# A 3x3 convolution by row transforms: sums of product pairs accumulated in PSUM on a seed from ScalarE

## Chip, cores and metric

The kernel runs on one core of a Trainium2 chip. The metric is device microseconds (us) of one execution.

## The reference

```python
def _L0_conv_ref(x, weight):      # 3x3, padding 1, by FFT
    ...
def _gn(v, G=32, eps=1e-5):
    B_, C_, H_, W_ = v.shape
    g = v.reshape(B_, G, C_ // G, H_, W_)
    m = jnp.mean(g, axis=(2, 3, 4), keepdims=True)
    s = jnp.var(g, axis=(2, 3, 4), keepdims=True)
    return ((g - m) / jnp.sqrt(s + eps)).reshape(v.shape)
...
x = x + _L0_conv_ref(_gn(x), L0_conv_weight)
```

x is 32 images x 256 channels x 64 x 64 in float32, the weight 256 x 256 x 3 x 3: a group normalisation over 32 groups, a 3x3 convolution and a residual sum.

## The kernel before

An image is worked in two halves of 32 rows (u = 2i and 2i+1), the channels in two blocks of 128 partitions. The convolution is done over rows in a transformed form: four output rows come from six row combinations of the input (`transform`) with six combined weights, in three pairs (k = 0, 1, 2). So an image has six steps s (k = s mod 3). In a step TensorE makes, for both output blocks c, two products of 128 x 512 (b = 0, 1), 18 matmuls each: three taps, two input blocks, and three parts of a float32 product (high x high, high x low, low x high in float16). The products of c lie in a PSUM bank pair; there are three such sets, taken in turn by `q_set(k, c) = (2k + c) % 3`.

For k = 0 and 1 the sum and the difference of the two products are added to the output rows, which are made in place in `xbuf`; for k = 2 each product goes to one row of four.

The engines run their own programs in written order and are tied by semaphores:

- SyncE loads images and stores finished halves.
- TensorE: `product_set(c=0)`, `product_set(c=1)` for each step, and a small matmul for the mean (after s = 2) and for the variance (after s = 3) of the next image.
- ScalarE: `copy_first` copies the first product out of PSUM (for k = 1 twice, with two scales); `high_part` rounds the transformed rows to float16 for the step two ahead; `normalise` the second half at s = 0, and the first half of the next image at s = 3; `add_up` (s = 1) and `square_up` (s = 2 and s = 3) for the next image's statistics.
- VectorE: in a step `gather(c=0)`, `transform` for two steps ahead, `gather(c=1)`, `low_part` (what `high_part` rounded off). `gather` makes sum and difference of a pair (`sumdiff`) from the second product in PSUM and the copied first, and adds them to `xbuf`. At s = 3 `centre` stands ahead of it, `variance` and `make_gain` behind.

## Time and profile before

| what | value |
|---|---|
| median of 3 runs | 3055.8 us (3055.54 to 3056.25) |
| profiled execution | span 3054.3 us |
| mean granted TensorE clock | 0.995 of full speed |
| busy: TensorE, VectorE, ScalarE | 3005.8, 2475.6, 1394.3 us |
| moved by DMA | 271.02 MB, mean 89 GB/s |

The span runs from the first to the last instruction of the profiled execution. Busy times are sums over an engine's instructions; TensorE's overlap each other, so a busy TensorE isn't one at its peak. Whether an engine's wait costs anything is read from the chain that ended last and from who waits for whom.

### The profile page before, as it was taken

To read this page: it belongs to the slowest core of one execution; us is meant where nothing else is said; L and a number is where in the kernel's file an instruction comes from. 1 tells how busy PE (TensorE), PEld (TensorE's weight loads), DVE (VectorE), ACT (ScalarE), POOL (GpSimd) and SP (SyncE) were. 2 spreads that over 40 slices of the span, in tenths; PEclk is the share of its full clock that TensorE was granted. 3 is DMA by queue.
4 is the path that set the end of the run, shared out by engine and by line. 5 is a ranking of instruction groups with operands and counts; after the bars stand their busy time and mean duration, and the time that the engine had idled before them with its cause. 6 is when DMAs were issued, how large, how long until landed. Compare 5 with 4: busy or idle time off the path is not lost.

```text
span 3054.3 us, 35859 instructions
## 1 busy us (share of the span) xinstructions
PE 3005.8 (98%) x13988; PEld 1374.1 (45%) x13988; DVE 2475.6 (81%) x2081; ACT 1394.3 (46%) x1160; POOL 1.7 (0%) x10
## 2 busy tenths in 40 slices
PE   4999999999999999999999999999999999999999
PEld 2444444444444444444444444444444444444444
DVE  8878878788887788787888877887878878778876
ACT  5454444544444544445444445444454444554441
POOL 0000000000000000000000000000000000000000
PEclk7999999999999999999999999999999999999999
DMA  3122122122121221222222212212122122122111
GB/s 139 71 97 110 69 96 99 65 110 100 65 110 69 96 110 69 96 84 80 110 84 80 110 64 101 110 64 101 74 91 110 73 92 108 57 110 108 57 55 55
DMA packets 37168, 271.02 MB, mean 89 GB/s; under 512 B 4128, under 2 KB 4128, under 8 KB 4128
## 3 DMA queue, kind: packets, MB, share of 16 engines
q1 hardware_dynamic: 37152, 270.81, 23.0%
q8 instruction: 10, 0.16, 0.0%
q14 instruction: 6, 0.05, 0.0%
HBM read 136.58 MB, written 134.22 MB: 89 GB/s over the span
## 4 chain that ended last, share of the span: by engine, by line
PE 98%; DVE 1%; ACT 1%; DMA 0%; issue 0%; DVEq 0%; SPq 0%
PE prod L333 98%; ACT junk L212 0%; DMA xbuf<-in_L_conv_weight_dram 0%; ACT xn L234 0%; PE stat L342 0%; PE stat L347 0%; DVE xbuf L536 0%; DVE wmax L521 0%; DVE w_row L549 0%; PE prod L369 0%; DVE v_lo L463 0%; DVE diff L436 0%; ACT v_hi L245 0%; DVE sumdiff L549 0%; DVE u_lo L541 0%; DVE xbuf L553 0%
## 5 line engine op out<-in xcount | busy, mean ns | idle before, releaser
L333 PE MATMUL prod<-v_hi,u_hi 128*128 128x504 f16 (+1 forms) x4608 | 1750.4, 380 | 17.7 <-DVE v_lo L463 17.7
L333 PE MATMUL prod<-v_hi,u_lo 128*128 128x504 f16 (+1 forms) x4608 | 1750.4, 380 | 0.0
L333 PE MATMUL prod<-v_lo,u_hi 128*128 128x504 f16 (+1 forms) x4608 | 1750.4, 380 | 0.0
L333 PEld LDWEIGHTS prod<-v_hi,u_hi 128*128 128x128 f16 x4608 | 456.3, 99 | 555.8 <-issue 18.9
L245 ACT ACTIVATE v_hi<-vrow 128x2048 f16<-128x2048 f32 x192 | 366.3, 1908 | 735.7 <-DVE vrow L452 536.5
L333 PEld LDWEIGHTS prod<-v_hi,u_lo 128*128 128x128 f16 x4608 | 451.1, 98 | 545.6 <-issue 1.4
L333 PEld LDWEIGHTS prod<-v_lo,u_hi 128*128 128x128 f16 x4608 | 451.1, 98 | 538.0 <-issue 1.1
L480 DVE SCALAR_TENSOR_TENSOR sumdiff<-prod,unsc,first 128x512 f32<-128x512 f32 x256 | 191.7, 749 | 492.1 <-ACT first L260 276.3
L463 DVE TENSOR_TENSOR v_lo<-vrow,v_hi 128x2048 f16<-128x2048 f32 x192 | 439.1, 2287 | 41.7 <-ACT v_hi L245 41.7
L258 ACT ACTIVATE first<-prod,unsc 128x512 f32<-128x512 f32 x256 | 174.7, 682 | 645.8 <-PE prod L333 645.8
L487 DVE TENSOR_TENSOR xbuf<-xbuf,sumdiff 128x2048 f32<-128x2048 f32 x128 | 293.3, 2292 | 4.4
L444 DVE TENSOR_TENSOR diff<-xn 128x4096 f32<-128x4096 f32 x64 | 282.6, 4416 | 0.0
L212 ACT ACTIVATE junk<-xbuf,negmean 128x4096 f16<-128x4096 f32 x64 | 237.0, 3703 | 76.6 <-DVE negmean L385 76.6
L234 ACT ACTIVATE xn<-xbuf,shift,gain 128x2048 f32<-128x2048 f32 x128 | 263.2, 2080 | 0.0
L206 ACT ACTIVATE junk<-xbuf 128x4096 f16<-128x4096 f32 x64 | 231.0, 3610 | 15.8 <-DMA xbuf<-in_x_dram 12.3
L482 DVE SCALAR_TENSOR_TENSOR sumdiff<-prod,unsc,first 128x512 f32<-128x512 f32 x256 | 190.0, 742 | 0.0
L490 DVE TENSOR_TENSOR xbuf<-xbuf,sumdiff 128x1024 f32<-128x1024 f32 x128 | 156.8, 1225 | 4.4
L491 DVE SCALAR_TENSOR_TENSOR xbuf<-sumdiff,xbuf 128x1024 f32<-128x1024 f32 x128 | 156.0, 1219 | 0.0
L436 DVE SCALAR_TENSOR_TENSOR diff<-xn 128x2048 f32<-128x2048 f32 x64 | 146.2, 2285 | 3.3 <-ACT xn L237 3.3
L457 DVE SCALAR_TENSOR_TENSOR vrow<-diff 128x2048 f32<-128x2048 f32 x64 | 146.2, 2284 | 0.0
L495 DVE SCALAR_TENSOR_TENSOR xbuf<-prod,unsc,xbuf 128x512 f32<-128x512 f32 x128 | 95.6, 747 | 9.0 <-PE prod L333 9.0
L497 DVE SCALAR_TENSOR_TENSOR xbuf<-prod,unsc,xbuf 128x512 f32<-128x512 f32 x128 | 95.1, 743 | 0.0
(56 smaller groups left out, 629.3 us busy)
## 6 DMA issues: line engine op xcount, KB each, us to landing
xbuf<-in_x_dram SPq DMA_DIRECT2D x128, 1024.0 KB, 6.4
out_dram<-xbuf SPq DMA_DIRECT2D x128, 1024.0 KB, 3.9
xbuf<-in_L_conv_weight_dram SPq DMA_DIRECT2D x2, 1152.0 KB, 6.3
```

Source lines behind the costliest of these rows:

```text
L206: nc.scalar.activation(junk[:, :, :], xbuf[:, par, :, c, :], ACT.Copy, accum_out=sums[:, 0, c:c + 1]).then_inc(sums_ready, 1)
L212: nc.scalar.activation(junk[:, :, :], xbuf[:, par, :, c, :], ACT.Square, bias=negmean[:, c:c + 1], accum_out=sums[:, 1, c:c + 1]).then_inc ...
L234: ins = nc.scalar.activation(xn[:, 1:HALF + 1, c, :], rows, ACT.Identity, bias=shift[:, c:c + 1], scale=gain[:, c:c + 1])
L245: nc.scalar.activation(v_hi[:, k].rearrange("p t j c w -> p (t j c w)"), vrow[:, :, :, :, :].rearrange("p t j c w -> p (t j c w)"), ACT.Co ...
L258: ins = nc.scalar.activation(first[:, c, 0, :], bank, ACT.Copy, scale=unsc[:, 0, c:c + 1])
L333: ins = nc.tensor.matmul(bank[:, :, o0:o1], u[:, j, col:col + P], v[:, k, :, b, ci, o0 + kw - 1:o1 + kw - 1], start=(n == 0), stop=(n == 3 ...
L444: nc.vector.tensor_tensor(diff[:, :, :, :, :].rearrange("p t r c w -> p (t r c w)"), flat[:, 2 * R:(HALF + 2) * R], flat[:, 0:HALF * R], A ...
L463: nc.vector.tensor_tensor(lo, vrow[:, :, :, :, :].rearrange("p t j c w -> p (t j c w)"), hi, ALU.subtract).then_inc(v_ready, 1)
L480: nc.vector.scalar_tensor_tensor(sumdiff[:, c, :, 0, :], m[1], pos, f[0], ALU.mult, ALU.add)
L482: nc.vector.scalar_tensor_tensor(sumdiff[:, c, :, 1, :], m[1], neg if k == 0 else neg2, f[k], ALU.mult, ALU.add).then_inc(set_read, 1)
L487: nc.vector.tensor_tensor(x2, x2, both, ALU.add).then_inc(rows_added, 1)
L490: nc.vector.tensor_tensor(x2[:, :, 0, :], x2[:, :, 0, :], sd, ALU.add)
```

## The change

The pair's sum is no longer made by VectorE. TensorE makes the first product of both c, then the second of both; the second is accumulated on its bank, into which ScalarE has copied the first (`seed`), with no matmul that resets the bank (`fresh` false). `prime` writes each such bank once at the start. Right behind the seed ScalarE writes `twice`, the first product times two (four for k = 1). When the second product is complete, ScalarE copies the sum to `sumdiff` (`copy_sum`), and VectorE makes the difference as `twice` minus the sum (minus twice the sum for k = 1) from SBUF alone. Products of k = 2 (`ends`) stay as they were. New semaphores: `started`, `seeded`, `summed`, `ends_done`, `sums_copied`, `diff_made`; `set_read` now counts the k = 2 gathers alone.

```diff
@@ -63,7 +63,7 @@
-        first = sb("first", [P, CH, 2, NPIX], f32)
+        twice = sb("twice", [P, CH, TILES, W], f32)
...
@@ -239,27 +243,30 @@
                                                    scale=gain[:, c:c + 1])
                 ins.then_inc(norm_ready, 1)
-            def high_part(g, k):
-                wait_all(act, (vrow_ready, g + 1), (products_done, 2 * g - 4))
+            def high_part(g, k, freed=()):
+                wait_all(act, (vrow_ready, g + 1), *freed)
                 nc.scalar.activation(v_hi[:, k].rearrange("p t j c w -> p (t j c w)"),
                                      vrow[:, :, :, :, :].rearrange("p t j c w -> p (t j c w)"),
                                      ACT.Copy).then_inc(v_hi_ready, 1)
-            def copy_first(u, k, c):
-                q = 6 * u + 2 * k + c
-                if k == 2:
-                    return
-                bank = prod[:, q_set(k, c), 0, :]
-                wait_all(act, (products_done, q + 1), (set_read, q - 3 if k == 0 else q - 1))
-                ins = nc.scalar.activation(first[:, c, 0, :], bank, ACT.Copy, scale=unsc[:, 0, c:c + 1])
-                if k == 1:
-                    ins = nc.scalar.activation(first[:, c, 1, :], bank, ACT.Copy,
-                                               scale=unsc[:, 1, c:c + 1])
-                ins.then_inc(first_ready, 1)
+            def seed(u, k, c):
+                n = 4 * u + 2 * k + c
+                a, b = (prod[:, q_set(k, c), m, :] for m in range(2))
+                wait_all(act, (started, n + 1), (diff_made, n - 1))
+                nc.scalar.activation(b, a, ACT.Copy).then_inc(seeded, 1)
+                nc.scalar.activation(twice[:, c, :, :].rearrange("p t w -> p (t w)"), a, ACT.Copy,
+                                     scale=unsc[:, 1 + k, c:c + 1])
+            def copy_sum(u, k, c):
+                n = 4 * u + 2 * k + c
+                b = prod[:, q_set(k, c), 1, :].rearrange("p (t w) -> p t w", w=W)
+                wait_all(act, (summed, n + 1), (fours_added if k == 0 else rows_added,
+                                                2 * u + c - 1 if k == 0 else 2 * u + c + 1))
+                nc.scalar.activation(sumdiff[:, c, :, 0, :], b, ACT.Copy,
+                                     scale=unsc[:, 0, c:c + 1]).then_inc(sums_copied, 1)
             def high_weights(n, j, src, factor):
                 if n < 4:
...
@@ -269,12 +276,18 @@
             def image(i, par, last=False):
                 for s in range(6):
                     u, k, g = 2 * i + s // 3, s % 3, 6 * i + s
-                    copy_first(u, k, 0)
+                    if k < 2:
+                        seed(u, k, 0)
+                        seed(u, k, 1)
                     if s == 3 and not last:
                         square_up(i + 1, 1 - par, 1)
-                    copy_first(u, k, 1)
+                    if k < 2:
+                        copy_sum(u, k, 0)
                     if not (last and s >= 4):
-                        high_part(g + 2, (k + 2) % 3)
+                        used = (summed, 4 * u + 2 * k) if k else (ends_done, 2 * u)
+                        high_part(g + 2, (k + 2) % 3, (used,))
+                    if k < 2:
+                        copy_sum(u, k, 1)
                     if s == 0:
                         normalise(i, par, 1)
                     if not last:
...
@@ -313,28 +326,54 @@
         @block.tensor
         def _(pe):
-            def product_set(i, s, c, wait_weights=False):
-                q = 12 * i + 2 * s + c
-                k = s % 3
+            def product(k, b, c, fresh):
+                bank = prod[:, q_set(k, c), b, :].rearrange("p (t w) -> p t w", w=W)
+                n = 0
+                for kw in (1, 0, 2):
+                    o0, o1 = max(0, 1 - kw), W - max(0, kw - 1)
+                    for ci in range(CH):
+                        col = (kw * CH + ci) * C + c * P
+                        for u, v in ((u_hi, v_hi), (u_hi, v_lo), (u_lo, v_hi)):
+                            ins = nc.tensor.matmul(bank[:, :, o0:o1], u[:, PAIRS[k][b], col:col + P],
+                                                   v[:, k, :, b, ci, o0 + kw - 1:o1 + kw - 1],
+                                                   start=(fresh and n == 0), stop=(n == 3 * KW * CH - 1),
+                                                   skip_group_check=True)
+                            n += 1
+                return ins
+            def prime():
+                pe.wait_ge(u_ready, 2)
+                for set_ in range(SETS):
+                    nc.tensor.matmul(prod[:, set_, 1, :], u_hi[:, 1, 0:P], u_hi[:, 1, 0:NPIX], start=True,
+                                     stop=True, skip_group_check=True)
+            def pair(i, s, wait_weights=False):
+                k, u = s % 3, 2 * i + s // 3
                 if wait_weights:
                     pe.wait_ge(u_ready, 2 * (k + 1))
-                wait_all(pe, (v_ready, 6 * i + s + 1 if c == 0 else 0), (set_read, q - SETS + 1))
-                for b, j in enumerate(PAIRS[k]):
-                    bank = prod[:, q_set(k, c), b, :].rearrange("p (t w) -> p t w", w=W)
-                    n = 0
-                    for kw in (1, 0, 2):
-                        o0, o1 = max(0, 1 - kw), W - max(0, kw - 1)
-                        for ci in range(CH):
-                            col = (kw * CH + ci) * C + c * P
-                            for u, v in ((u_hi, v_hi), (u_hi, v_lo), (u_lo, v_hi)):
-                                ins = nc.tensor.matmul(bank[:, :, o0:o1], u[:, j, col:col + P],
-                                                       v[:, k, :, b, ci, o0 + kw - 1:o1 + kw - 1],
-                                                       start=(n == 0), stop=(n == 3 * KW * CH - 1))
-                                n += 1
-                ins.then_inc(products_done, 1)
+                wait_all(pe, (v_ready, 6 * i + s + 1))
+                for c in range(CH):
+                    if (k, c) in ((0, 1), (1, 0)):
+                        wait_all(pe, (set_read, 2 * u - 1 + k))
+                    else:
+                        wait_all(pe, (sums_copied, 4 * u if k == 0 else 4 * u + 1))
+                    product(k, 0, c, True).then_inc(started, 1)
+                for c in range(CH):
+                    wait_all(pe, (seeded, 4 * u + 2 * k + c + 1))
+                    product(k, 1, c, False).then_inc(summed, 1)
+            def ends(i, s, wait_weights=False):
+                u = 2 * i + s // 3
+                if wait_weights:
+                    pe.wait_ge(u_ready, 6)
+                wait_all(pe, (v_ready, 6 * i + s + 1))
+                for c in range(CH):
+                    wait_all(pe, (sums_copied, 4 * u + 2 + c))
+                    product(2, 0, c, True)
+                    product(2, 1, c, True).then_inc(ends_done, 1)
             def group_mean(i):
...
@@ -349,8 +388,10 @@
             def image(i, last=False, first=False):
                 for s in range(6):
-                    for c in range(CH):
-                        product_set(i, s, c, wait_weights=first and s < 3 and c == 0)
+                    if s % 3 < 2:
+                        pair(i, s, wait_weights=first and s < 3)
+                    else:
+                        ends(i, s, wait_weights=first and s < 3)
                     if s == 2 and not last:
                         group_mean(i + 1)
                     if s == 3 and not last:
...
@@ -372,6 +413,7 @@
             group_mean(0)
             group_var(0)
             pe.wait_ge(wt_ready, 9)
+            prime()
             image(0, first=True)
             with pe.Fori(1, LAST) as i:
                 image(i)
...
@@ -465,33 +507,28 @@
             def gather(u, par, h, k, c):
-                q = 6 * u + 2 * k + c
                 xr = xbuf[:, par, h, c, :].rearrange("p (t r w) -> p t r w", r=4, w=W)
                 x2 = xbuf[:, par, h, c, :].rearrange("p (t s m) -> p t s m", s=2, m=2 * W)
                 m = [prod[:, q_set(k, c), b, :].rearrange("p (t w) -> p t w", w=W) for b in range(2)]
-                f = [first[:, c, b, :].rearrange("p (t w) -> p t w", w=W) for b in range(2)]
                 sd = sumdiff[:, c, :, :, :].rearrange("p t b w -> p t (b w)")
-                pos, neg, neg2 = (unsc[:, n, c:c + 1] for n in (0, 2, 3))
+                n, pos = 4 * u + 2 * k + c, unsc[:, 0, c:c + 1]
                 if k < 2:
-                    wait_all(dve, (first_ready, 4 * u + 2 * k + c + 1),
-                             (fours_added, 2 * u + c - 1) if k == 0 else (rows_added, 2 * u + c + 1))
-                    nc.vector.scalar_tensor_tensor(sumdiff[:, c, :, 0, :], m[1], pos, f[0], ALU.mult,
-                                                   ALU.add)
-                    nc.vector.scalar_tensor_tensor(sumdiff[:, c, :, 1, :], m[1], neg if k == 0 else neg2,
-                                                   f[k], ALU.mult, ALU.add).then_inc(set_read, 1)
+                    dve.wait_ge(sums_copied, n + 1)
+                    nc.vector.scalar_tensor_tensor(sumdiff[:, c, :, 1, :], sumdiff[:, c, :, 0, :],
+                                                   -1.0 - k, twice[:, c, :, :], ALU.mult,
+                                                   ALU.add).then_inc(diff_made, 1)
+                    dve.wait_ge(diff_made, n + 1)
                 if k == 0:
-                    dve.wait_ge(set_read, q + 1)
                     both = sd.unsqueeze(2).broadcast_to([P, TILES, 2, 2 * W])
                     nc.vector.tensor_tensor(x2, x2, both, ALU.add).then_inc(rows_added, 1)
                 if k == 1:
-                    dve.wait_ge(set_read, q + 1)
+                    dve.wait_ge(rows_added, 2 * u + c + 1)
                     nc.vector.tensor_tensor(x2[:, :, 0, :], x2[:, :, 0, :], sd, ALU.add)
                     nc.vector.scalar_tensor_tensor(x2[:, :, 1, :], sd, 4.0, x2[:, :, 1, :], ALU.mult,
                                                    ALU.add).then_inc(fours_added, 1)
                 if k == 2:
-                    wait_all(dve, (products_done, q + 1), (fours_added, 2 * u + c + 1))
+                    wait_all(dve, (ends_done, 2 * u + c + 1), (fours_added, 2 * u + c + 1))
                     nc.vector.scalar_tensor_tensor(xr[:, :, 0, :], m[0], pos, xr[:, :, 0, :], ALU.mult,
                                                    ALU.add)
                     nc.vector.scalar_tensor_tensor(xr[:, :, 3, :], m[1], pos, xr[:, :, 3, :], ALU.mult,
```

Left out are the semaphores' declarations, the store's count on `set_read`, the table of scales, and `prime()` ahead of the image loop.

ScalarE's program at steps s = 0 and 1 of the first image, before: the end of the `copy_first` pair of step 0 (L258), `high_part` (L245), `normalise` (L228 to L234), and step 1's first copy.

```order
L258 ACTIVATE first<-prod,unsc 128x512 [waits products_done] x2
L245 ACTIVATE v_hi<-vrow 128x2048 [waits vrow_ready]
L228 ACTIVATE xn<-xn 128x128 [waits diff_ready]
L231 ACTIVATE xn<-zrow 128x128 [waits edge_copied]
L234 ACTIVATE xn<-xbuf,shift,gain 128x32x64 x2
L258 ACTIVATE first<-prod,unsc 128x512 [waits set_read,products_done]
```

The same place in the changed kernel: seed and `twice` of c = 1 (L258, L259), the two copies of sums (L268) around `high_part` (L249), `normalise` (L232 to L238), and step 1's first seed.

```order
L258 ACTIVATE prod<-prod 128x512 [waits started]
L259 ACTIVATE twice<-prod,unsc 128x512
L268 ACTIVATE sumdiff<-prod,unsc 128x8x64 [waits summed]
L249 ACTIVATE v_hi<-vrow 128x2048 [waits vrow_ready]
L268 ACTIVATE sumdiff<-prod,unsc 128x8x64 [waits summed]
L232 ACTIVATE xn<-xn 128x128 [waits diff_ready]
L235 ACTIVATE xn<-zrow 128x128 [waits edge_copied]
L238 ACTIVATE xn<-xbuf,shift,gain 128x32x64 x2
L258 ACTIVATE prod<-prod 128x512 [waits diff_made,started]
```

A copy that waits for TensorE has come behind `high_part`, and what stands behind `normalise` is now a seed.

ScalarE's program from `add_up` of step 1 to step 3, before (L206 `add_up`, L245 `high_part`, L212 `square_up`, L258 `copy_first`):

```order
L206 ACTIVATE junk,sums<-xbuf 128x4096 [waits squares_ready,x_loaded10,x_loaded00]
L206 ACTIVATE junk,sums<-xbuf 128x4096 [waits sums_ready,x_loaded11,x_loaded01]
L245 ACTIVATE v_hi<-vrow 128x2048 [waits products_done,vrow_ready]
L212 ACTIVATE junk,sums<-xbuf,negmean 128x4096 [waits negmean_ready]
L258 ACTIVATE first<-prod,unsc 128x512 [waits set_read,products_done]
L212 ACTIVATE junk,sums<-xbuf,negmean 128x4096 [waits squares_ready]
L258 ACTIVATE first<-prod,unsc 128x512 [waits set_read,products_done]
```

The same place in the changed kernel (L210 `add_up`, L249 `high_part`, L216 `square_up`, L258 and L259 seed and `twice`, L268 copy of the sum):

```order
L210 ACTIVATE junk,sums<-xbuf 128x4096 [waits squares_ready,x_loaded10,x_loaded00]
L210 ACTIVATE junk,sums<-xbuf 128x4096 [waits sums_ready,x_loaded11,x_loaded01]
L249 ACTIVATE v_hi<-vrow 128x2048 [waits summed,vrow_ready]
L216 ACTIVATE junk,sums<-xbuf,negmean 128x4096 [waits negmean_ready]
L258 ACTIVATE prod<-prod 128x512 [waits diff_made,started]
L259 ACTIVATE twice<-prod,unsc 128x512
L258 ACTIVATE prod<-prod 128x512 [waits diff_made,started]
L259 ACTIVATE twice<-prod,unsc 128x512
L216 ACTIVATE junk,sums<-xbuf,negmean 128x4096 [waits squares_ready]
L268 ACTIVATE sumdiff<-prod,unsc 128x8x64 [waits fours_added,summed]
L249 ACTIVATE v_hi<-vrow 128x2048 [waits ends_done,vrow_ready]
L268 ACTIVATE sumdiff<-prod,unsc 128x8x64 [waits fours_added,summed]
```

Both seeds of step 3 stand between the two `square_up`, and the copies of its sums behind the second.

VectorE's program at step 3, before: second half of the c = 0 gather (L482, L487), `transform` (L457), the c = 1 gather, variance (L393).

```order
L385 TENSOR_SCALAR negmean<-stat 128x2 [waits mean_ready]
L480 SCALAR_TENSOR_TENSOR sumdiff<-prod,unsc,first 128x8x64 [waits fours_added,first_ready]
L482 SCALAR_TENSOR_TENSOR sumdiff<-prod,unsc,first 128x8x64
L487 TENSOR_TENSOR xbuf<-xbuf,sumdiff 128x2048 [waits set_read]
L457 SCALAR_TENSOR_TENSOR vrow<-diff 128x2048 [waits v_ready]
L480 SCALAR_TENSOR_TENSOR sumdiff<-prod,unsc,first 128x8x64 [waits fours_added,first_ready]
L482 SCALAR_TENSOR_TENSOR sumdiff<-prod,unsc,first 128x8x64
```

The same place in the changed kernel: `centre` (L427), the c = 0 gather (L518, L524), `transform` (L499), the c = 1 gather, variance (L435).

```order
L427 TENSOR_SCALAR negmean<-stat 128x2 [waits mean_ready]
L518 SCALAR_TENSOR_TENSOR sumdiff<-sumdiff,twice 128x8x64 [waits sums_copied]
L524 TENSOR_TENSOR xbuf<-xbuf,sumdiff 128x2048 [waits diff_made]
L499 SCALAR_TENSOR_TENSOR vrow<-diff 128x2048 [waits v_ready]
L518 SCALAR_TENSOR_TENSOR sumdiff<-sumdiff,twice 128x8x64 [waits sums_copied]
L524 TENSOR_TENSOR xbuf<-xbuf,sumdiff 128x2048 [waits diff_made]
```

One instruction of a gather is gone, the other (L518) waits for ScalarE's copy of the sum; the order is the same.

## Rows read from the trace of the kernel before

**Rows 1.** The page: busy us, share of span, instructions of each engine.

```profile
PE 3005.8 (98%) x13988; PEld 1374.1 (45%) x13988; DVE 2475.6 (81%) x2081; ACT 1394.3 (46%) x1160; POOL 1.7 (0%) x10
```

**Rows 2.** Waits of TensorE: who for whom, us in total, times, longest.

```profile
PE prod L333 <- DVE v_lo L463: 17.7, 1, 17.7
```

**Rows 3.** The chain that ended last: start us, us, what.

```profile
1519.46 77.82 PE prod L333 x360
...
1613.09 77.82 PE prod L333 x360
```

**Rows 4.** The page, groups: instructions xcount, busy us, mean ns, idle before.

```profile
L480 DVE SCALAR_TENSOR_TENSOR sumdiff<-prod,unsc,first 128x512 f32<-128x512 f32 x256 | 191.7, 749 | 492.1 <-ACT first L260 276.3
...
L206 ACT ACTIVATE junk<-xbuf 128x4096 f16<-128x4096 f32 x64 | 231.0, 3610 | 15.8 <-DMA xbuf<-in_x_dram 12.3
```

**Rows 5.** VectorE in time: start us, us, instruction.

```profile
1497.23 4.42 DVE L444 TENSOR_TENSOR diff<-xn 128x4096 f32<-128x4096 f32 x1
...
1506.02 2.29 DVE L463 TENSOR_TENSOR v_lo<-vrow,v_hi 128x2048 f16<-128x2048 f32 x1 [0.66 <-ACT v_hi L245]
...
1512.82 0.75 DVE L480 SCALAR_TENSOR_TENSOR sumdiff<-prod,unsc,first 128x512 f32<-128x512 f32 x1 [4.44 <-ACT first L258]
...
1514.27 2.29 DVE L487 TENSOR_TENSOR xbuf<-xbuf,sumdiff 128x2048 f32<-128x2048 f32 x1
...
1516.48 2.29 DVE L457 SCALAR_TENSOR_TENSOR vrow<-diff 128x2048 f32<-128x2048 f32 x1
...
1526.02 0.16 DVE L402 RECIPROCAL gn<-gn 128x2 f32<-128x2 f32 x1
...
1534.83 1.23 DVE L490 TENSOR_TENSOR xbuf<-xbuf,sumdiff 128x1024 f32<-128x1024 f32 x1
...
1537.11 2.28 DVE L436 SCALAR_TENSOR_TENSOR diff<-xn 128x2048 f32<-128x2048 f32 x1
```

**Rows 6.** A product's end and ScalarE behind it, in time.

```profile
1558.21 0.38 PE L333 MATMUL prod<-v_hi,u_hi 128*128 128x512 f16 x1
...
1558.42 0.69 ACT L258 ACTIVATE first<-prod,unsc 128x512 f32<-128x512 f32 x1 [0.72 <-PE prod L333]
```

**Rows 7.** The start of the kernel, in time, TensorE and VectorE.

```profile
17.82 2.47 PE L369 MATMUL prod<-ident,xbuf 128*128 128x128 f32 x20
...
22.47 0.38 PE L342 MATMUL stat<-sums,group_avg 128*128 128x2 f32 x2 [2.18 <-ACT junk L206]
...
47.15 2.29 DVE L463 TENSOR_TENSOR v_lo<-vrow,v_hi 128x2048 f16<-128x2048 f32 x1 [0.31 <-ACT v_hi L245]
...
49.59 0.58 PE L333 MATMUL prod<-v_hi,u_hi 128*128 128x512 f16 x1 [17.70 <-DVE v_lo L463]
```

**Rows 8.** ScalarE's instructions in time.

```profile
1508.41 3.71 ACT L212 ACTIVATE junk<-xbuf,negmean 128x4096 f16<-128x4096 f32 x1 [2.43 <-DVE negmean L385]
...
1512.12 0.67 ACT L258 ACTIVATE first<-prod,unsc 128x512 f32<-128x512 f32 x1
...
1512.69 3.70 ACT L212 ACTIVATE junk<-xbuf,negmean 128x4096 f16<-128x4096 f32 x1
...
1527.26 0.31 ACT L231 ACTIVATE xn<-zrow 128x128 f32<-128x128 f32 x1 [3.12 <-DVE shift L413]
...
1532.11 0.67 ACT L258 ACTIVATE first<-prod,unsc 128x512 f32<-128x512 f32 x1
...
1566.78 1.90 ACT L245 ACTIVATE v_hi<-vrow 128x2048 f16<-128x2048 f32 x1
...
1568.58 0.30 ACT L228 ACTIVATE xn<-xn 128x128 f32<-128x128 f32 x1
...
1569.13 4.07 ACT L234 ACTIVATE xn<-xbuf,shift,gain 128x2048 f32<-128x2048 f32 x2
```

**Rows 9.** Stretches: us, busy us per engine, PEclk, DMA share, GB/s.

```profile
24.00:26.00 2.00, 0.00 (x0) 0.00 (x0) 2.00 (x2) 2.00 (x1) 0.00 (x0) 0.60 0.00 0
...
49.50:54.60 5.10, 5.01 (x12) 1.75 (x13) 5.07 (x2) 0.37 (x1) 0.00 (x0) 0.50 0.00 0
```

More of the change, by code:

```diff
@@ L123, in groupnorm_conv3x3_residual @@
         v_ready = sem("v_ready")
[L124 to L125 removed]
+        started = sem("started")
+        seeded = sem("seeded")
+        summed = sem("summed")
+        ends_done = sem("ends_done")
+        sums_copied = sem("sums_copied")
         set_read = sem("set_read")
+        diff_made = sem("diff_made")
         rows_added = sem("rows_added")
```

8 lines of the change are left out of this document (3 added, 5 removed).

## The prediction

> **What bounds the kernel now.** I read the page's busy shares first [rows 1]: TensorE is busy 98% of the 3054.3 us, VectorE 81%, ScalarE 46%. Busy time alone doesn't say who waits, so next the waits: in the steady loop TensorE waits for nobody; its one wait on the image loop's data is 17.7 us at the start [rows 2]. The chain that ended last shows the rhythm [rows 3]: the same stretch of 360 matmuls starts at 1519.46 and again at 1613.09, so an image takes 93.63 us, and 18 matmuls (one product) take 77.82 / 20 = 3.89 us. Its 24 products take 93.4 us of it; the rest is two stops of 0.11 us for the matmuls of the statistics. So nothing that VectorE saves can shorten the loop, and anything that makes TensorE wait lengthens it.
>
> **What the change removes, adds and moves.** VectorE loses 256 differences and 256 sums read from PSUM (0.75 us each [rows 4]) and gets 256 differences from SBUF. Price of one: 128x1024 takes 1.23 us and 128x2048 2.29 us [rows 5], so 512 columns take about 0.7 us: 256 x (1.5 - 0.7) = 205 us of busy time less, hidden under TensorE, worth nothing. ScalarE gets 768 copies for 384, 384 x 0.67 = 257 us more, 54% busy; by volume that is hidden too. TensorE's matmuls stay 4608 x 3; the three priming ones fall in its 17.7 us idle time.
>
> What costs is order. Before, a product pair was read only after TensorE had finished it, and TensorE needed its bank pair back only two pairs, 15.6 us, later. Now TensorE itself needs the seed: in a step it runs first products c=0 and c=1, and the second product of c=0 waits for a seed that ScalarE can write only after the first one. The slack is one product, 3.89 us: ScalarE sees a product's end 0.21 us after TensorE has issued the last matmul [rows 6], a copy takes 0.67 us, and a woken TensorE starts some 0.16 us later (the first product's data were written at 49.43, it began at 49.59: an estimate from [rows 7]). So a seed must begin by 3.9 - 0.2 - 0.8 = 2.8 us after it may. And ScalarE works in program order; the new copy of the sum of c=1 stands behind the high part, which waits for VectorE's row transform, which now starts only after the c=0 gather, whose data come 11.9 us into the step, where the first product pair came at 7.8.
>
> I walk one image, with zero at its first matmul. Durations are start-to-start: copy 0.57, its reader 0.70 later, high part 1.8, squares 3.71, normalise of the second half 4.53, of the first half 4.85 [rows 8]; gather with k=0: 0.72 + 2.21 = 2.93, with k=1: 0.72 + 2.28 = 3.0 (the 0.72 is the 0.6 of the difference and 0.12 for its consumer's wait), with k=2 1.32; transforms 2.3 (k=2), 2.3 + 2.28 + 0.1 = 4.7 (k=0), 4.45 + 2.28 + 0.1 = 6.8 (k=1), each until the high part behind it starts; low part 2.2; low part's start to the squares behind it 2.39; gain 1.24 [rows 5].
>
> *Steps 0 and 1.* Seeds at 4.1 and 8.0, in time. The sum of c=0 is complete at 11.89; copy; gather 12.59 to 15.52; transform k=2, high part 17.84 to 19.65; only then copy of c=1, then normalise 20.22 to 24.75. Step 1 began at 15.57, its first seed was needed for 23.35; it is written 24.75 to 25.42, TensorE goes on at 25.58: **2.23 us late**.
>
> *Steps 1 to 3.* Sum of c=0 at 29.68, gather 30.38, transform k=0 33.38, high part 38.09, copy of c=1 39.90 (the two additions, 3.6 us and a readout each [rows 4], then end at 48.0 and delay nobody), gather c=1 40.60, low part 43.60, gather k=2 45.80, transform k=1 47.12, high part 53.96, low part 55.91, centre, squares of c=0 58.30 to 62.01. Only behind them stands step 3's first seed, written by 62.69; TensorE goes at 62.85. Step 3 started at 49.04, so it was due at 56.83: **6.02 us late**.
>
> *Steps 3 and 4.* After the seeds and `twice`, squares of c=1 64.31 to 68.02, copy of the c=0 sum, gather 68.72, transform, high part 73.97, copy of c=1 75.78, gather 76.48, variance 79.41, low part, gain 81.68, normalise 82.92 to 87.77. Step 4's first seed stands behind it; TensorE goes at 88.61, where 78.52 was due: **10.09 us late**.
>
> *Steps 4 and 5* let it catch up: sum at 92.71, high part 101.12, gather c=1 103.63, low part 106.63 to 108.83, gather k=2, transform k=1, high part 116.99 to 118.80. The next image starts at 111.96, its seed, written by 119.48, is due at 119.74. So the walk closes on itself, with 0.1 us to spare, and the period is 93.63 + 18.33 = 111.96 us.
>
> The sum: 32 images have the first wait, 31 the others (the last image prepares no successor): 32 x 2.23 + 31 x 16.11 = 571 us; at the start of image 0 the first seed stands behind ScalarE's weights, 1.6 us. 3054.3 + 572.5 = 3626.8.
>
> **The clock term.** Matmuls after an idle time can be slow. The transposes ended at 20.29, two small matmuls ran until 22.85, and in 24 to 26 us the granted clock averaged 0.60, so it left full speed at about 24.4: 4.1 us after the last dense work [rows 7, 9]. When the products began at 49.59, 5.1 us passed at clock 0.50 (1.2 GHz) with 12 matmuls, where the full pace gives 23.6: 2.5 us lost. The 10.09 us wait is longer than 4.1, so I charge 2.5 in step 4. The 6.02 us wait is longer too, but not by much: I take it in four images of five, and there 1.07 us of the loss lies under squares of c=1 (sum ready at 66.95, ScalarE free at 68.02), which leaves 1.4 x 0.8 = 1.1. The 2.23 us wait is shorter than 4.1: nothing. 31 x 3.6 = 112 us, bounds 0 (no fall) and 31 x 3.9 + 32 x 2.5 = 201 us.
> The Trainium skill, "TensorE: Matmul & The Clock Gate", HAM oscillation, says that bursts separated by waits start throttled each time. By that rule all of the long waits are charged, 31 x 3.9 = 121 us; without it the kernel would pay only the waits, 3627 us. The one fall in this trace [rows 7, 9] agrees.
>
> **The unseen price** is the seed, a ScalarE copy from PSUM to PSUM. Nearest row: the copy from PSUM to SBUF, 0.67 us [rows 8]. Half of it would give back 0.3 us at each of three seeds and 0.6 in the queue of step 3, some 1.5 us per image or 47 us; twice it costs 0.7 at each of three waits, 0.7 more where the second seed stands ahead of the squares, and 0.6 in step 0, 3.3 us per image or 102 us. I take the row's 0.67.
> The Trainium skill, "ScalarE: Activation LUTs", What happens when an `exp` ACTIVATE runs, holds PSUM to be the faster place for ScalarE to write; by it the sum would move towards the lower bound, at most 47 us; no row here shows it.
>
> Sum: 3626.8 + 112 = 3739; the median of the runs is 1.5 us above the profiled span, and I add a few us for the margin of 0.1 us in step 0 not holding everywhere: **3745 us**.
>
> **Rivals.**
> A: the seeds are in time and TensorE never waits: no change, 3056 (within the 0.2% that a measurement here can tell). For it speaks ScalarE's share, 54% after the change. Against it the order: normalise and the squares stand directly ahead of step 1's, 3's and 4's seeds, 4.5 to 4.9 us each against 2.8 us of slack. It decides at a seed that begins 2.8 us after its product. It would need the high part not to wait for the gather, and it does.
> B (ends faster): VectorE's 205 us come off the path: 3056 - 205 = 2851 at best. It would need TensorE to wait for VectorE, and it does nowhere after the start [rows 2].
> C: waits as walked but no fall of the clock: 3628.
> D: the clock falls in step 1's wait too: 3745 + 32 x 2.5 = 3825.
> E: the seed costs double: 3745 + 102 = 3847.
> F: the step 3 wait doesn't arise, as its chain (eleven links over two steps) is shorter than walked by 6 us: 3745 - 31 x (6.0 + 1.1) = 3525.
>
> **Chances.** Forecast (all three waits, clock falls in the long ones, seed near 0.67) 0.68; C 0.09; D 0.07; E 0.06; F 0.06; A 0.03; B 0.01. F, A and B are left out of the range below; D lies in it, and the upper end stops ahead of E, lower end just over C, which a slightly cheaper seed or a longer walk could move across it: 3635 to 3830. Faster 0.01, same 0.03, slower 0.96.
>
> **What the profile after would show.** The waits list: TensorE, second products, waiting for ScalarE's seed, 95 times, with three lengths near 2.2, 6 and 9 to 10 us; some 550 us in total. An image of about 115.6 us in the chain. Granted clock 0.5 for some 5 us behind the 10 us wait, full behind the 2 us one. ScalarE 257 us busier, VectorE 205 us less. The high part's wait for the transform grows in steps 1 and 3. It would be wrong if ScalarE's order in the steps let the seed pass the normalise, or if a copy into PSUM is priced otherwise.

## The result: 3753.6 us, 1.23 times the time before

| kernel | median us | runs | profiled span us |
|---|---|---|---|
| before | 3056.0 | 4 | 3054.3 |
| changed | 3753.6 (3752.8 to 3754.5) | 4 | 3751.1 |

The ratio is 1.228 (95% interval 1.2265 to 1.230). The forecast was 3745 us, with a range of 3635 to 3830.

The profile after, first the page with busy us, share and instructions of each engine, the share of each in the chain that ended last, and the groups that answer to [rows 4]:

```profile
PE 3194.0 (85%) x13991; PEld 1408.4 (38%) x13991; DVE 2298.8 (61%) x1824; ACT 1597.7 (43%) x1544; POOL 1.7 (0%) x10
...
PE 42%; issue 24%; DVE 22%; ACT 11%; DVEq 0%; ACTq 0%; DMA 0%; SPq 0%
...
L518 DVE SCALAR_TENSOR_TENSOR sumdiff<-sumdiff,twice 128x512 f32<-128x512 f32 x256 | 177.2, 692 | 1353.2 <-ACT sumdiff L268 1353.2
...
L249 ACT ACTIVATE v_hi<-vrow 128x2048 f16<-128x2048 f32 x192 | 366.7, 1910 | 1461.5 <-DVE vrow L494 625.8
...
L268 ACT ACTIVATE sumdiff<-prod,unsc 128x512 f32<-128x512 f32 x256 | 173.8, 679 | 377.5 <-PE prod L338 377.5
...
L259 ACT ACTIVATE twice<-prod,unsc 128x512 f32<-128x512 f32 x256 | 170.1, 665 | 0.0
...
L258 ACT ACTIVATE prod<-prod 128x512 f32<-128x512 f32 x256 | 148.1, 578 | 2.1 <-PE prod L338 2.1
```

The same share of the chain before:

```profile
PE 98%; DVE 1%; ACT 1%; DMA 0%; issue 0%; DVEq 0%; SPq 0%
```

TensorE's busy share fell from 98% [rows 1] to 85%, and all engines are less busy as a share of the longer span, so no engine's volume is the bound. The chain, which was TensorE for 98%, is TensorE for 42% now; for a third of the span it runs over VectorE (22%) and ScalarE (11%), and 24% is "issue", time in which the engine waited for nothing that the profile shows. VectorE's difference from SBUF takes 692 ns and the seed 578 ns, 0.1 us less than the copy to SBUF (679).

The waits of TensorE, which had one row in the loop's data before [rows 2] (us in total, times, longest):

```profile
PE prod L338 <- ACT prod L258: 510.1, 95, 8.6
...
PE stat L386 <- ACT junk L216: 8.6, 1, 8.6
```

95 waits, all for the seed: once in image 0 at the start, 32 times in step 1, 31 times in steps 3 and 4. One image in time shows the three (the matmul that ended a wait, with the idle time ahead of it), the two small matmuls for the mean and the variance, and the same point of the next image:

```profile
1493.42 0.28 PE L381 MATMUL stat<-sums,group_avg 128*128 128x2 f32 x2
...
1507.36 0.61 PE L338 MATMUL prod<-v_hi,u_hi 128*128 128x512 f16 x1 [5.86 <-ACT prod L258]
...
1517.90 0.28 PE L386 MATMUL stat<-sums,group_avg 128*128 128x2 f32 x2
...
1534.62 0.61 PE L338 MATMUL prod<-v_hi,u_hi 128*128 128x512 f16 x1 [8.64 <-ACT prod L258]
...
1586.12 0.39 PE L338 MATMUL prod<-v_hi,u_hi 128*128 128x512 f16 x1 [1.87 <-ACT prod L258]
...
1609.47 0.28 PE L381 MATMUL stat<-sums,group_avg 128*128 128x2 f32 x2
```

From mean to mean 1609.47 - 1493.42 = 116.05 us; [rows 3] gave 93.63. The waits cost, from start to start and less one matmul's 0.22, 6.02, 8.80 and 2.03 us (the bracket gives the idle time without the last matmul's own tail). What is left of the 22.4 us is the pace behind two of them. Stretches of the granted clock, columns as in [rows 9]:

```profile
1494.00:1500.00 6.00, 6.00 (x29) 2.73 (x28) 5.93 (x5) 1.32 (x1) 0.00 (x0) 1.00 0.22 90
...
1507.30:1512.50 5.20, 5.14 (x13) 1.82 (x14) 0.00 (x0) 5.20 (x6) 0.00 (x0) 0.50 0.37 150
...
1534.60:1539.80 5.20, 5.18 (x13) 1.85 (x14) 0.00 (x0) 1.65 (x3) 0.00 (x0) 0.50 0.00 0
```

The same view behind the 2 us wait:

```profile
1585.00:1590.00 5.00, 3.88 (x18) 1.78 (x19) 1.33 (x1) 2.75 (x5) 0.00 (x0) 1.00 0.00 0
```

At clock 1.00, 29 matmuls are counted in 6 us. Behind the 6.0 and the 8.8 us wait 13 are counted in 5.2 us at 0.50, the lower of the two levels (1.2 GHz); each takes 0.427 us from start to start, 0.21 more than at full pace: 26 x 0.21 = 5.4 us per image. Behind the 2.0 us wait the clock is whole. Sum: 16.85 + 5.4 = 22.3 of 22.4.

ScalarE's program in time, from the high part of step 2 to step 4, answers to [rows 8]:

```profile
1498.68 1.91 ACT L249 ACTIVATE v_hi<-vrow 128x2048 f16<-128x2048 f32 x1 [6.07 <-DVE vrow L494]
...
1503.02 3.71 ACT L216 ACTIVATE junk<-xbuf,negmean 128x4096 f16<-128x4096 f32 x1 [2.43 <-DVE negmean L427]
...
1506.72 0.58 ACT L258 ACTIVATE prod<-prod 128x512 f32<-128x512 f32 x1
...
1508.88 3.70 ACT L216 ACTIVATE junk<-xbuf,negmean 128x4096 f16<-128x4096 f32 x1
...
1514.21 0.69 ACT L268 ACTIVATE sumdiff<-prod,unsc 128x512 f32<-128x512 f32 x1 [1.53 <-PE prod L338]
...
1520.18 1.91 ACT L249 ACTIVATE v_hi<-vrow 128x2048 f16<-128x2048 f32 x1 [5.28 <-DVE vrow L499]
1522.00 0.67 ACT L268 ACTIVATE sumdiff<-prod,unsc 128x512 f32<-128x512 f32 x1
...
1529.14 0.31 ACT L235 ACTIVATE xn<-zrow 128x128 f32<-128x128 f32 x1 [3.12 <-DVE shift L455]
...
1533.99 0.57 ACT L258 ACTIVATE prod<-prod 128x512 f32<-128x512 f32 x1
```

The seed at 1506.72 stands behind the high part (which waited for the transform, L494) and the squares of c=0. These waited for VectorE's `centre` (`negmean`), which stands behind the low part in VectorE's program; the mean itself was made at 1493.42. TensorE starts at 1507.36. The next one, at 1533.99, ends a row of squares, copy, high part, copy, normalise, in which ScalarE itself waits for VectorE, as VectorE waits for it. Nobody is busy all the time, and each is waited for.

### The profile page after: what moved, and what is told of

Same layout as the page of the kernel before. It is cut to its first block, busy times and chain, and to the rows that moved or that the text cites. A ratio compares the mean times of both kernels' runs of the same rounds, so it can differ in the third digit from the quotient of the medians.

```text
span 3751.1 us, 36046 instructions
## 1 busy us (share of the span) xinstructions
PE 3194.0 (85%) x13991; PEld 1408.4 (38%) x13991; DVE 2298.8 (61%) x1824; ACT 1597.7 (43%) x1544; POOL 1.7 (0%) x10
## 4 chain that ended last, share of the span: by engine, by line
PE 42%; issue 24%; DVE 22%; ACT 11%; DVEq 0%; ACTq 0%; DMA 0%; SPq 0%
PE prod L338 42%; DVE vrow L499 4%; DVE diff L486 4%; ACT sumdiff L268 3%; DVE sumdiff L518 3%; ACT xn L238 3%; DVE v_lo L505 2%; DVE xbuf L528 2%; DVE diff L478 2%; ACT v_hi L249 2%; ACT prod L258 1%; DVE vrow L494 1%; DVE vrow L482 1%; ACT xn L241 1%; DVE xbuf L534 1%
## 5 line engine op out<-in xcount | busy, mean ns | idle before, releaser
L338 PE MATMUL prod<-v_hi,u_hi 128*128 128x504 f16 (+1 forms) x4608 | 1826.7, 396 | 511.2 <-ACT prod L258 510.1
L338 PE MATMUL prod<-v_lo,u_hi 128*128 128x504 f16 (+1 forms) x4608 | 1816.6, 394 | 0.0
L338 PE MATMUL prod<-v_hi,u_lo 128*128 128x504 f16 (+1 forms) x4608 | 1812.8, 393 | 0.0
L518 DVE SCALAR_TENSOR_TENSOR sumdiff<-sumdiff,twice 128x512 f32<-128x512 f32 x256 | 177.2, 692 | 1353.2 <-ACT sumdiff L268 1353.2
L249 ACT ACTIVATE v_hi<-vrow 128x2048 f16<-128x2048 f32 x192 | 366.7, 1910 | 1461.5 <-DVE vrow L494 625.8
L338 PEld LDWEIGHTS prod<-v_hi,u_lo 128*128 128x128 f16 x4608 | 466.9, 101 | 594.1 <-issue 86.3
L338 PEld LDWEIGHTS prod<-v_lo,u_hi 128*128 128x128 f16 x4608 | 465.0, 101 | 562.4 <-issue 69.5
L268 ACT ACTIVATE sumdiff<-prod,unsc 128x512 f32<-128x512 f32 x256 | 173.8, 679 | 377.5 <-PE prod L338 377.5
L524 DVE TENSOR_TENSOR xbuf<-xbuf,sumdiff 128x2048 f32<-128x2048 f32 x128 | 293.4, 2292 | 4.4
L216 ACT ACTIVATE junk<-xbuf,negmean 128x4096 f16<-128x4096 f32 x64 | 237.0, 3704 | 76.6 <-DVE negmean L427 76.6
L238 ACT ACTIVATE xn<-xbuf,shift,gain 128x2048 f32<-128x2048 f32 x128 | 263.0, 2079 | 0.0
L210 ACT ACTIVATE junk<-xbuf 128x4096 f16<-128x4096 f32 x64 | 231.2, 3612 | 15.8 <-DMA xbuf<-in_x_dram 12.3
L259 ACT ACTIVATE twice<-prod,unsc 128x512 f32<-128x512 f32 x256 | 170.1, 665 | 0.0
L258 ACT ACTIVATE prod<-prod 128x512 f32<-128x512 f32 x256 | 148.1, 578 | 2.1 <-PE prod L338 2.1
L499 DVE SCALAR_TENSOR_TENSOR vrow<-diff 128x2048 f32<-128x2048 f32 x64 | 146.1, 2283 | 0.0
L532 DVE SCALAR_TENSOR_TENSOR xbuf<-prod,unsc,xbuf 128x512 f32<-128x512 f32 x128 | 95.3, 744 | 10.3 <-PE prod L338 10.3
```

The source lines that it names most:

```text
L210: nc.scalar.activation(junk[:, :, :], xbuf[:, par, :, c, :], ACT.Copy, accum_out=sums[:, 0, c:c + 1]).then_inc(sums_ready, 1)
L216: nc.scalar.activation(junk[:, :, :], xbuf[:, par, :, c, :], ACT.Square, bias=negmean[:, c:c + 1], accum_out=sums[:, 1, c:c + 1]).then_inc ...
L238: ins = nc.scalar.activation(xn[:, 1:HALF + 1, c, :], rows, ACT.Identity, bias=shift[:, c:c + 1], scale=gain[:, c:c + 1])
L249: nc.scalar.activation(v_hi[:, k].rearrange("p t j c w -> p (t j c w)"), vrow[:, :, :, :, :].rearrange("p t j c w -> p (t j c w)"), ACT.Co ...
L268: nc.scalar.activation(sumdiff[:, c, :, 0, :], b, ACT.Copy, scale=unsc[:, 0, c:c + 1]).then_inc(sums_copied, 1)
L338: ins = nc.tensor.matmul(bank[:, :, o0:o1], u[:, PAIRS[k][b], col:col + P], v[:, k, :, b, ci, o0 + kw - 1:o1 + kw - 1], start=(fresh and n ...
```

## Experiments

The edits are against the changed kernel, but for experiment 7. Times: spans of the profiled execution where periods are compared, medians where two times are. Experiments 2, 3, 4, 5 and 8 were executed once each; the executions of the others lie within 2.1 us of each other, so differences of tens of us are clear of the spread.

**1. Without the seed.**

```diff
 def seed(u, k, c):
-    nc.scalar.activation(b, a, ACT.Copy).then_inc(seeded, 1)
     nc.scalar.activation(twice...)
...
 for c in range(CH):
-    wait_all(pe, (seeded, 4 * u + 2 * k + c + 1))
-    product(k, 1, c, False).then_inc(summed, 1)
+    product(k, 1, c, True).then_inc(summed, 1)
```

> The changed kernel without the seed: ScalarE no longer copies the first product onto the second bank, and the second products start afresh and wait for nobody on ScalarE. So the sum that is added lacks the first product; everything else stays: the order of the products, `twice`, the copies of the sums, VectorE's differences from SBUF. Theory (TensorE's waits for the seed are the whole loss, 16.9 us per image and what the clock loses behind them): no wait of TensorE after the start, image period 93.6 us as before, time 3054 to 3062 us. Rival (the new order of the products, or ScalarE's and VectorE's longer chains, cost by themselves, through the release of banks or through the rows of the next step): a period above 95 us, time above 3100 us.

Measured: 3389.2 us, 1.109 times before (1.107 to 1.111), span 3387.7. Theory's period and time missed, and the rival's bounds hold: about half of the loss (363 of 697 us) goes with the seed, and the other half stays. TensorE's waits, same view as above:

```profile
PE prod L337 <- DVE v_lo L503: 159.8, 32, 5.8
PE stat L384 <- ACT junk L216: 83.6, 32, 8.4
```

TensorE in time, from the mean of one image to that of the next:

```profile
1560.14 0.28 PE L379 MATMUL stat<-sums,group_avg 128*128 128x2 f32 x2
...
1578.43 0.38 PE L384 MATMUL stat<-sums,group_avg 128*128 128x2 f32 x2 [2.43 <-ACT junk L216]
...
1615.73 0.61 PE L337 MATMUL prod<-v_hi,u_hi 128*128 128x512 f16 x1 [5.78 <-DVE v_lo L503]
...
1663.76 0.28 PE L379 MATMUL stat<-sums,group_avg 128*128 128x2 f32 x2
```

From mean to mean 103.62 us in this image. Now TensorE waits at the variance for the squares (2.4 us) and at the next image's start for VectorE's low part (5.8 us), with 6 to 14 slow matmuls behind the low part's wait. In 11 of the 30 images from the second on, 7 or 8 slow matmuls stand behind the 2.4 us wait as well, and the other wait is 4.1 us. So under the seed's waits lies a second chain, through gather, transform, high part, squares and normalise, that makes an image (3387.7 - 3054.3) / 31 = 10.8 us longer than TensorE needs. My theory for this run, that the seed's waits are the whole loss, is wrong: they are the last of two limits.

**2. Normalise inside step 1.**

```diff
 if k < 2:
     seed(u, k, 0)
+    if s == 1:
+        normalise(i, par, 1)
     seed(u, k, 1)
...
-if s == 0:
-    normalise(i, par, 1)
```

> The changed kernel with the normalise of the second half moved from the end of step 0 to between the two seeds of step 1. Theory (program order on ScalarE: the seed stands behind the normalise): the 2.03 us wait in step 1 is gone in all 32 images and the rest of the chain moves up with it, since step 3's seed hangs on step 1's sums: 3751 - 65 = 3686 us, 63 waits instead of 95. Rival (the wait is given back later, as step 3's seed hangs on VectorE and not on step 1's sums): step 3's wait grows from 5.9 to 7.9 us and the time stays at 3745 to 3752 us.

Measured: 3648.1 us (span 3646.4). TensorE's waits for the seed:

```profile
PE prod L338 <- ACT prod L258: 451.2, 63, 8.6
```

These are 63 waits, of 5.86 and 8.64 us as in the changed kernel. The wait in step 1 is gone and nothing of it came back. But 105 us went, where 65 were expected. In an image of this run 9 and 11 matmuls run at the slow pace in place of 13 and 13; 6 x 0.21 = 1.3 us, 1.3 x 31 = 40 us, is the rest, which neither theory nor rival had.

**3. Squares of c=0 behind step 3's seeds.**

```diff
 if s == 3 and not last:
+    square_up(i + 1, 1 - par, 0)
     square_up(i + 1, 1 - par, 1)
...
-if s == 2:
-    square_up(i + 1, 1 - par, 0)
```

> The changed kernel with the squares of c=0 moved behind step 3's seeds, directly ahead of the squares of c=1. Theory (the waits are one chain: what the seed gains in step 3 is paid in step 4, since both squares now stand ahead of the c=0 sum, the variance, and the normalise ahead of step 4's seed): step 3's wait and its fall of the clock disappear, step 4's wait grows from 8.8 to 13 or 14 us; period about 112 us, time about 3630 us. Rival (the waits are independent): step 4's wait stays at 8.8 to 9 us, period 107.3, time about 3480 us.

Measured: 3629.5 us (span 3627.8). TensorE's waits in the loop, by line:

```profile
PE prod L337 <- ACT prod L258: 435.8, 64, 12.1
PE stat L385 <- ACT junk L216: 53.3, 32, 9.2
```

The two that are new or longer, in time:

```profile
1576.05 0.38 PE L385 MATMUL stat<-sums,group_avg 128*128 128x2 f32 x2 [1.43 <-ACT junk L216]
...
1596.30 0.61 PE L337 MATMUL prod<-v_hi,u_hi 128*128 128x512 f16 x1 [12.06 <-ACT prod L258]
```

Step 3's 6 us wait is gone, step 4's has grown from 8.6 to 12.1 (theory had 13 or 14), and a wait at the variance matmul (1.4 us), which theory didn't have, is new; so the match of the time, 3629.5 against 3630, is in part luck. A seed that is made early hands more than half of its wait on: step 3 lost 6.0 us of wait and 2.7 of slow matmuls, 8.7 in all, but the kernel only (3751.1 - 3627.8) / 31 = 4.0 us per image. 4.7 us came back: from start to start 3.4 in step 4 and 1.6 at the variance, less the few slow matmuls that are missing behind step 4's wait (10 in this image, 6 to 14 in others, 13 in the changed kernel).

**4. TensorE busy in its waits.**

```diff
     product(k, 0, c, True).then_inc(started, 1)
+for _ in range(filler):     # 27 in step 3, 40 in step 4
+    nc.tensor.matmul(spare[:, :], u_hi[:, 1, 0:P], u_hi[:, 1, 0:NPIX], start=True, stop=True, ...)
 for c in range(CH):
     wait_all(pe, (seeded, 4 * u + 2 * k + c + 1))
```

> The changed kernel with matmuls on a spare bank, which nobody reads, put ahead of TensorE's wait for the first seed of step 3 (27, 5.8 us) and of step 4 (40, 8.7 us), so that TensorE is busy where it waited. Theory (the clock falls in these waits and costs 5.6 us per image in matmuls at half speed): the granted clock stays at 1.0 in the loop, no product runs at 425 ns per matmul, and the seeds come no earlier than before: period 93.6 + 2.0 + 6.0 + 9.9 = 111.6 us, time about 3615 us, 137 us less although TensorE does 67 matmuls per image more. Rival (the slow products are not from idleness): the clock still falls behind the waits, and the time stays at 3751 us or rises.

Measured: 3617.9 us (span 3616.2), mean granted clock 0.996 against 0.925, no matmul at the slow pace in the image loop behind its start. TensorE's waits for the seed:

```profile
PE prod L339 <- ACT prod L259: 97.1, 64, 2.3
```

Those of steps 1 and 4 in time (step 3's is filled to its end):

```profile
1530.62 0.39 PE L339 MATMUL prod<-v_hi,u_hi 128*128 128x512 f16 x1 [1.88 <-ACT prod L259]
...
1593.54 0.39 PE L339 MATMUL prod<-v_hi,u_hi 128*128 128x512 f16 x1 [1.12 <-ACT prod L259]
```

With 67 matmuls more per image, 2077 in all, the kernel is 135 us faster: (3751.1 - 3616.2) / 31 = 4.35 us per image is what the falling clock costs net. The rest of the 5.4 us of slow matmuls lies under squares that ScalarE does anyway. The waits show it: step 4's, with its 40 matmuls, is 40 x 0.216 + 1.28 = 9.92 us here, from start to start, and was 8.80; the slow matmuls of step 3 had taken 1.1 us out of it.

**5. The seed twice.**

```diff
+nc.scalar.activation(b, a, ACT.Copy).then_inc(half_seeded, 1)
+wait_all(act, (half_seeded, n + 1))
 nc.scalar.activation(b, a, ACT.Copy).then_inc(seeded, 1)
```

> The changed kernel with each seed written twice, the second time after a wait for the first, so that a seed costs some 0.65 us more (0.52 us from start to start of two copies, and the wait). Theory (the seeds and what ScalarE does around them are one chain through the image, with no slack left at any of the four pairs): each place adds its 0.65 us, five times per image (steps 1, 3, 4, 0 and once more where both seeds stand ahead of the squares), 31 x 3.3 = 101 us: 3835 to 3870 us. Rival (only TensorE's three waits count, and ScalarE has slack between them): 3 x 0.65 us per image, 3812 us; or none, where the clock gives back what the seed takes: 3751.

Measured: 3864.7 us (span 3863.0), inside what theory gave, but not by its sum. TensorE's waits for the seed, and the granted clock behind the wait in step 1:

```profile
PE prod L341 <- ACT prod L261: 580.8, 127, 9.3
...
1634.50:1638.50 4.00, 3.96 (x11) 1.52 (x12) 0.00 (x0) 2.23 (x4) 0.00 (x0) 0.57 0.00 0
```

An image takes 119.47 us, 3.4 more than in the changed kernel. TensorE waits 0.54, 2.65, 6.63 and 9.42 us in it: the three waits are 0.6 us longer each and step 0 has one of its own, 2.4 us together, not 3.3. The other 1.0 us is slow matmuls: the clock now falls behind the 2.65 us wait too, with 8 or 9 of them, and a few less stand behind the long waits (12 and 11). So three of the four pairs have no slack, and step 0 has 0.6 - 0.54, less than 0.1 us. My fifth 0.65 us is not there; the match of the total is luck.

**6. ScalarE's program in another order.**

```diff
 if k < 2:
-    seed(u, k, 0)
+    if s != 4:
+        seed(u, k, 0)
+    if s == 1:
+        normalise(i, par, 1)
+    if s == 3 and not last:
+        square_up(i + 1, 1 - par, 0)
     seed(u, k, 1)
-if s == 3 and not last:
-    square_up(i + 1, 1 - par, 1)
-if k < 2:
+    if s == 3 and not last:
+        square_up(i + 1, 1 - par, 1)
+    if s == 4 and not last:
+        root_up(i + 1)
     copy_sum(u, k, 0)
+    if s == 4 and not last:
+        normalise(i + 1, 1 - par, 0)
+    copy_sum(u, k, 1)
+if s == 3:
+    seed(u, 1, 0)
 if not (last and s >= 4):
     ...high_part(g + 2, (k + 2) % 3, (used,))
-if k < 2:
-    copy_sum(u, k, 1)
-if s == 0:
-    normalise(i, par, 1)
-if not last:
-    ...add_up (s = 1), square_up of c=0 (s = 2), root_up and normalise (s = 3)
+if s == 1 and not last:
+    add_up(i + 1, 1 - par)
```

> The changed kernel with the same instructions on every engine, but ScalarE's program in another order: the copy of the c=1 sum ahead of the high part; the normalise of the second half between step 1's seeds; the squares of c=0 between step 3's seeds, those of c=1 behind them; step 4's first seed at the end of step 3, ahead of its high part; root and normalise of the next image in step 4 around the copy of the c=0 sum. Theory (the loss is in the order of ScalarE's program and not in what the change adds): no seed begins later than 2.8 us after its product, TensorE waits for nobody after the start, period 93.6 us, time 3055 to 3062 us, the same as the kernel before within 0.2%. Rival (the later sums keep VectorE's chain too long at any order, or ScalarE's added copies cost): period 95 us or more, time above 3100 us.

Measured: 3057.6 us over 11 runs, 1.0006 times before (0.9997 to 1.0015): no difference that the measurement tells, and 696 us less than the changed kernel with the same instructions on every engine. The page:

```profile
PE 3007.7 (98%) x13991; PEld 1372.4 (45%) x13991; DVE 2290.3 (75%) x1824; ACT 1603.2 (52%) x1544; POOL 1.7 (0%) x10
```

The chain that ended last, two neighbouring images:

```profile
210.12 77.82 PE prod L338 x360
303.75 77.82 PE prod L338 x360
```

TensorE's waits of the image loop, each once, at the start:

```profile
PE prod L338 <- DVE v_lo L505: 1.2, 1, 1.2
...
PE prod L338 <- ACT prod L258: 1.1, 1, 1.1
```

An image is 303.75 - 210.12 = 93.63 us again. VectorE's busy time is 2290 us against 2476, ScalarE's 1603 against 1394; neither moves the end. It doesn't beat the kernel before: TensorE is busy 98% of the span in both.

**7. The kernel before with the new order of the products.** The edit is against the kernel before: for k = 0 and 1 TensorE's loop over (b, c) is (0,0), (0,1), (1,0), (1,1) in place of (0,0), (1,0), (0,1), (1,1); ScalarE and VectorE do what they did.

> The kernel before (copies of the first product, VectorE makes sum and difference from PSUM) with one thing of the change: for k = 0 and 1 TensorE makes the first products of both c and then the second ones, so that the c=0 pair is complete 11.7 us into a step in place of 7.8. Theory (3.9 us later sums lengthen the chain over gather, transform, high part and squares; in the earlier run without the seed TensorE still waited 12 us per image for rows, for the variance and in slow products, and this is the part of it that the order alone brings): a wait of about 1 us per image at the variance matmul behind step 3, as ScalarE's squares end 1.1 us after the step, time 3060 to 3100 us. Rival (the order costs nothing, and those 10 us per image come from the copies of sums behind the high part): 3056 us. Second rival (it brings all of them): 3389 us.

Measured: 3097.2 us, 1.013 times before (1.012 to 1.015), span 3095.3. The wait that grew, in total and then in time:

```profile
PE stat L346 <- ACT junk L212: 41.0, 32, 8.7
```

One of the 31 in the loop:

```profile
1540.42 0.38 PE L346 MATMUL stat<-sums,group_avg 128*128 128x2 f32 x2 [1.04 <-ACT junk L212]
```

The longest, 8.7 us, stands at the start and was there before. The others take 1.04 us and a matmul's tail, 1.2 us from start to start: 31 x 1.2 = 37 of the 41 us that the span grew by, where 1.1 each was walked; the two small matmuls behind the wait take 0.24 us in place of 0.14, from start to start, which is 3 us of the rest. The order of the products alone costs 1.3 of the second chain's 10.8 us. The rest comes with what else the change does, the place of the copies of sums and the longer work on ScalarE; no run divides it.

**8. The copy of c=1 ahead of the high part.**

```diff
+if k < 2:
+    copy_sum(u, k, 1)
 if not (last and s >= 4):
     used = ...
     high_part(g + 2, (k + 2) % 3, (used,))
-if k < 2:
-    copy_sum(u, k, 1)
```

> The changed kernel with the copy of the c=1 sum ahead of the high part instead of behind it, in every step. Theory (the copy behind the high part, which waits for the transform, holds VectorE's c=1 gather and with it low part, next transform, squares and normalise): the waits shrink to about 1.6, 3.3 and 7.2 us, with one or two slow stretches of the clock left: period 108 to 110 us, time 3510 to 3560 us. Rival (its place doesn't matter, as VectorE has the transform to do in the meantime): 3751 us.

Measured: 3509.2 us (span 3507.5), 244 us less for one exchange of places. TensorE's waits for the seed:

```profile
PE prod L338 <- ACT prod L258: 346.4, 95, 7.1
```

The waits are 1.46, 3.37 and 7.26 us in 16 of the 30 images from the second on, where 1.6, 3.3 and 7.2 were walked. In the other 14 the clock falls behind the 3.37 us wait already, and step 4's wait is 6.16 us. The same stretch behind that wait in two neighbouring images:

```profile
1519.80:1523.80 4.00, 4.00 (x19) 1.87 (x20) 0.00 (x0) 4.00 (x4) 0.00 (x0) 1.00 0.43 182
1627.00:1631.00 4.00, 4.00 (x11) 1.49 (x12) 0.00 (x0) 4.00 (x4) 0.00 (x0) 0.58 0.45 188
```

The period is 108.2 us on average, and the time lies 0.8 us under the lower end of what theory gave.

## Why the prediction was right, and where not

**The mechanism** held: TensorE's second products wait for a seed that stands in ScalarE's program behind normalise and squares. 95 waits were forecast and 95 found. Experiment 6 shows that this order, and not what the change adds, is the cause; experiment 2 that step 1's wait is the normalise's, experiment 3 that steps 3 and 4 are one chain.

**The walk.** Its waits were 2.23, 6.02 and 10.09 us; found were 2.03, 6.02 and 8.80. The third must be read with the clock: slow matmuls ahead of it take their time out of it. With the clock whole (experiment 4) it is 9.92. So the walk was 0.2 us long in steps 1 and 4. The reason is the seed: from its start to TensorE's start I took 0.67 + 0.16 us, it is 1507.36 - 1506.72 = 0.64 us. The Trainium skill's "ScalarE: Activation LUTs" (What happens when an `exp` ACTIVATE runs) holds PSUM to be the faster place for ScalarE to write; the rows agree, 578 ns for the seed against 665 and 679 for the copies to SBUF. But the seed is also the only one of the three without a scale, and no run separates the two.

In step 3 the seed is as much shorter, and yet 6.02 was found as walked. The gather with k=1, which stands twice in that chain, takes 1477.99 - 1474.89 = 3.10 us to the instruction behind it, where I took 3.0:

```profile
1474.89 0.69 DVE L518 SCALAR_TENSOR_TENSOR sumdiff<-sumdiff,twice 128x512 f32<-128x512 f32 x1 [4.61 <-ACT sumdiff L268]
...
1477.99 2.28 DVE L478 SCALAR_TENSOR_TENSOR diff<-xn 128x2048 f32<-128x2048 f32 x1
```

Two errors cancel there; the exact 6.02 is luck. One reading in the prediction is worded wrongly: in [rows 6] the matmul at 1558.21 is the next product's first, so ScalarE starts 0.21 us after that one and 0.42 after the last matmul of its own product (1558.00). The walk counts from the former, so its sums stand.

**The clock term** was the mis-sized one: 3.6 us per image, and it costs 4.35 (experiment 4). I took the fall behind the 6 us wait in four images of five, and 2.5 us each; it came in every image of the loop, from the third on with 13 slow matmuls, 2.7 us. This term is 23 us short. The 4.1 us that I set each wait against was the time of one fall and is no bound: the clock fell behind each 2.65 us wait of experiment 5, and behind some waits of 2.6 us in experiment 1 and of 3.37 in experiment 8, though not behind the others. The Trainium skill, "TensorE: Matmul & The Clock Gate" (HAM oscillation), has every burst behind such a wait start throttled; by it the term was 121 us, and 135 were measured. The trace agrees for the 6.0 and the 8.8 us wait; behind the 2.03 us wait the clock stayed at 1.00. The other way go the walk's long seeds: without a clock term the sum gave 3626.8, experiment 4 measured 3616.2. The two, -10.6 + 23 = +12 us, bring the forecast's sum of 3739 to the measured 3751. Of the 6 us that I added to get 3745, 1.5 stand for the median above the span (2.5 measured). The rest, for the margin of step 0, had no cause: no wait shows in step 0 of the changed kernel, only with the seed twice.

**Rivals.** A (no wait) and B (VectorE's saving shows) are refuted by the waits. C (no fall) has its price now: 3618 in experiment 4, 3628 forecast. D (the clock falls in step 1's wait too) is refuted by the stretch 1585 to 1590 at clock 1.00. E (a seed at twice the price) was put at 3847 and measured at 3865 in experiment 5, by another sum than mine. F, a shorter chain to step 3, is what experiment 8 makes: it takes 2.6 us from the wait there, and from the others too.

**Busy times.** VectorE is 177 us less busy on the page, where 205 were forecast, and ScalarE 203 more, where 257 were. The page counts the overlap of neighbouring instructions once; added up by groups of instructions the differences are 204.5 and 230.6 us, and what is missing of the 257 is mostly the cheaper seed. Neither moved the end.

**What the prediction did not see** is the second chain of experiment 1: had the seed cost nothing, the changed kernel would still have taken 3388 us. It is in the walk's own numbers (the sum of c=0 at 11.9 us, the copy of c=1 behind the high part), but I read them only for the seeds.

What stays open: why the clock falls behind one wait and not behind another of the same length, and why its slow stretches differ in length (figures below); so the 40 us of experiment 2 are measured, not explained. How the second chain's 10.8 us divide between the copy's place and the longer work on ScalarE wasn't tried without the seed.

## What to carry to other kernels

When the bounding engine begins to need something from an engine that served it with slack before, the price isn't that engine's busy time (here 46%) but what stands ahead of the new instruction in its program; lay one period out by hand, engine by engine, with start-to-start times from the trace, and check each new need against the slack of its place. A wait that is mended alone may come back at the next place of the same chain (in experiment 3, 4.7 of 8.7 us came back); move all the waiting instructions, and the whole loss may go (experiment 6: 696 us for an order of lines). Take the clock's part apart by filling the wait with work: it was a fifth of this loss.
